# A graph attention layer: where the row of chunk maxima is scanned, carried back and taken within its slot

## The diff under test

On TensorE `carry_back` moves from behind `turn_hot(g + 1)` to behind `spread_k(g + 1, 0)`. On VectorE the row scan and the copy to `top` move behind `multiply(g, 1)`, `top_of_from` behind `add_sum(v, 2)`, and `top_of_to` and `shift_scores` behind `reduce(g)`. No instruction is added or removed.

```diff
@@ TensorE
                     if g + 1 < GR:
                         turn_hot(g + 1)
-                    if chunk_begins:
-                        carry_back(g // PER - 1)
                     if v >= 0:
                         sum_v(v, 2)
...
                         spread_k(g + 1, 0, tiles)
                     if chunk_ends:
                         turn_scores(g // PER)
+                    if chunk_begins:
+                        carry_back(g // PER - 1)
                     if v >= 0:
                         sum_v(v, 3)
@@ VectorE
                     if g < GR:
                         multiply(g, 0)
+                    if v >= 0:
+                        add_sum(v, 0, tiles)
+                    if g < GR:
+                        multiply(g, 1)
                     if chunk_begins:
                         scan_rows(g // PER - 1)
                         top_of_both(g // PER - 1)
                     if v >= 0:
-                        add_sum(v, 0, tiles)
-                    if g < GR:
-                        multiply(g, 1)
-                    if v >= 0:
                         add_sum(v, 1, tiles)
-                    if chunk_begins:
-                        top_of_from(g // PER - 1)
                     if g + 2 < GR:
                         build(g + 2)
-                    if chunk_begins:
-                        top_of_to(g // PER - 1)
                     if v >= 0:
                         add_sum(v, 2, tiles)
                     if chunk_begins:
-                        shift_scores(g // PER - 1)
+                        top_of_from(g // PER - 1)
                     if g < GR:
                         reduce(g)
+                    if chunk_begins:
+                        top_of_to(g // PER - 1)
+                        shift_scores(g // PER - 1)
```

## The computation

```python
h = relu(layernorm(x))
q, k, v = h @ Wq.T + bq, h @ Wk.T + bk, h @ Wv.T + bv      # 4 heads of 64
e  = einsum('ehd,ehd->eh', q[src], k[dst]) / 8
m  = segment_max(e, dst);  ex = exp(e - m[dst])
agg = segment_sum(ex / segment_sum(ex, dst)[dst] * v[src], dst)
# gate against a skip projection, layernorm, prelu, added to x;
# the second layer then takes a weighted mean over the edges
```

## Baseline

| | value |
|---|---|
| median of 3 runs | 1292.39 us (1291.54 to 1295.73) |
| profiled execution, its own time | 1292.83 us |
| its span | 1290.9 us |
| mean granted TensorE clock | 0.969 |
| PE (TensorE matmul) busy | 1150.1 us, 89% |
| DVE (VectorE) busy | 1061.4 us, 82% |
| ACT (ScalarE) busy | 885.9 us, 69% |
| POOL (GpSimd) busy | 826.0 us, 64% |

### Its profile

The page is one execution under the profiler, slowest core; times in us unless marked ns, Lnnn a source line. Parts: engine busy times, 40 slices in busy tenths (PEclk is TensorE's granted clock), DMA queues, the critical chain, the costliest instruction groups (busy, mean ns, idle before and its releaser), DMA issues. The chain is left out here.

```text
span 1290.9 us, 22240 instructions
## 1 busy us (share of the span) xinstructions
PE 1150.1 (89%) x5219; PEld 882.6 (68%) x5219; DVE 1061.4 (82%) x2575; ACT 885.9 (69%) x2613; POOL 826.0 (64%) x864
## 2 busy tenths in 40 slices
PE   5897899999999999999988775999999999999995
PEld 4675677777777777777764454678777777777763
DVE  5775699999999999999997896677778767776776
ACT  2232698999899989989994485577767757665620
POOL 4005677777777777777760203777777777777775
PEclk9898999999999999999999887999999999999988
DMA  7125677777777777777763013333333333333353
GB/s 206 51 107 173 191 208 214 213 213 210 215 213 212 213 214 213 211 214 215 212 190 120 0 50 94 107 109 108 112 107 109 107 110 110 108 107 109 109 175 109
DMA packets 78766, 195.69 MB, mean 152 GB/s; under 512 B 15690, under 2 KB 34546, under 8 KB 78644
## 3 DMA queue, kind: packets, MB, share of 16 engines
q0 software_dynamic: 54000, 169.58, 46.5%
q1 hardware_dynamic: 21134, 21.50, 5.3%
q10 hardware_dynamic: 3510, 3.20, 0.7%
HBM read 180.98 MB, written 13.24 MB: 150 GB/s over the span
## 5 line engine op out<-in xcount | busy, mean ns | idle before, releaser
L734 POOL DMA_INDIRECT ring<-qv_tab,v_src x440 | 428.7, 974 | 215.2 <-issue 88.4
L1468 POOL DMA_INDIRECT y_ring<-y_tab,e_idx x381 | 372.5, 978 | 191.2 <-issue 77.7
L795 ACT ACTIVATE ring<-ring 128x65 f32<-128x65 f32 x1720 | 431.7, 335 | 0.0
L1567 PE MATMUL bank<-y_ring,hot 128*128 x880 | 246.2, 400 | 46.6 <-SPq L1491 28.3
L1617 DVE SCALAR_TENSOR_TENSOR kx<-bank,rdeg,kx 128x256 f32 x440 | 212.7, 483 | 84.8 <-PE bank L1567 75.7
L854 PE MATMUL bank<-kx,hotT 128*128 x880 | 235.5, 392 | 39.0 <-ACT hotT L752 37.8
L1548 PE MATMUL bank<-y_parts,src_hot 128*128 128x512 f32 x875 | 266.3, 435 | 0.0
L868 PE MATMUL bank<-ring,hot 128*128 128x265 f32 x880 | 260.0, 394 | 2.9 <-DVE acc L1050 2.4
L1502 ACT ACTIVATE src_hot<-src_off,piece_id 128x640 fp32r<-128x640 f32 x175 | 144.8, 827 | 134.8 <-DVE src_off L1584 83.3
L1567 PEld LDWEIGHTS bank<-y_ring,hot 128*128 128x128 f32 x880 | 164.2, 195 | 100.4 <-issue 72.2
L854 PEld LDWEIGHTS bank<-kx,hotT 128*128 128x128 f32 x880 | 161.1, 191 | 94.3 <-issue 73.6
(11 more groups left out here) (269 smaller groups left out, 970.5 us busy)
## 6 DMA issues: line engine op xcount, KB each, us to landing
ring<-qv_tab,v_src POOLq DMA_INDIRECT x440, 3.8
qv_tab<-qv_out SPq DMA_DIRECT2D x25, 264.0 KB, 2.0
y_ring<-y_tab,e_idx POOLq DMA_INDIRECT x381, 2.8
y_tab<-acc SPq DMA_DIRECT2D x12, 256.0 KB, 2.6
out_dram<-kx ACTq DMA_DIRECT2D x24, 128.0 KB
xs<-in_x_dram SPq DMA_DIRECT2D x4, 640.0 KB, 12.7
kx<-in_x_dram SPq DMA_DIRECT2D x4, 640.0 KB
src_i<-in_src_dram SPq DMA_DIRECT2D x35, 64.0 KB, 2.9
```

The costliest lines, as they stand in the source:

```text
L734: pool.indirect_dma_start(one_step(r, 0, PITCH), None, qv_tab, bass.IndirectOffsetOnAxis(ap=v_src[:, r:r + 1], axis=0)).then_inc(got[r % R ...
L795: A.activation(part, part, ACT.Copy, scale=one_step(r, EX + h, EX + h + 1)).then_inc(scaled, 1)
L1468: pool.indirect_dma_start(y_ring[:, e % RH, :], None, y_tab, bass.IndirectOffsetOnAxis(ap=e_idx[:, e:e + 1], axis=0)).then_inc(y_got[e % R ...
L1567: T_.matmul(bank[r % SB][:, 0:D], hot[:, r % HR, :], y_ring[:, bass.ds(places[r % LOADED], 1), :], start=True, stop=True).then_inc(sums_do ...
```

## Forecast, written ahead of the run

The prediction took TensorE to set the first layer's pace. A loss of 1.1 us less about 0.15 us, 0.95 us a chunk over 21 chunks, gave about +20 us: 1312 us, range 1300 to 1322 us.

## On the chip

Slower: a run takes 1.9% more time than it did.

The changed kernel took 1316.43 us (median of 8 runs, 1314.89 to 1319.72) against 1292.3 us for the kernel before: a ratio of 1.0187, 95% interval 1.0173 to 1.0200, 24.1 us more. The time predicted was 1312 us (1300 to 1322). The profiled execution has a span of 1315.0 us (before: 1290.9) at a mean granted TensorE clock of 0.971 (before: 0.969); from 200 to 660 us the granted clock is 1.00 in both, so the clock has no part in the loss.

What follows compares the result with a forecast made beforehand.

Steps and rivals of the forecast that it cites:

- Step 1: First layer: TensorE sets the pace; removing VectorE's row-scan wait, 14.8 us over 22 chunks, mostly yields idle time elsewhere.
- The prediction's strongest case against itself: VectorE sets the pace, its 14.8 us wait goes: about 1278 us; chance of faster by over 0.3%: 0.07.
- Step 2: Chunk's first slot: VectorE's `diff` is ready near 405.8, not 403.74, about 2.0 us later, for ScalarE's exponentials.
- Step 3: ScalarE's next one-hot copy, behind the exponentials with 0.85 us slack, comes about 1.1 us later; TensorE waits.
- Step 4: TensorE, first slot: new stop of about 0.3 us before `spread_k`; about 0.15 us of semaphore stops around `carry_back` go.
- Step 5: Whole kernel: 1.1 us less about 0.15 is 0.95 us a chunk, times 21 chunks about +20 us.

Runs made afterwards that it cites:

- the repaired kernel: Changed kernel with reduce behind shift_scores and carry_back ahead of spread_k(g+1, 0): 1305.89 us, ratio 1.0094 against the kernel before.

## Afterwards

### Why the prediction was right, and where its terms were off

**The outcome and its cause.** The kernel went from 1292.3 to 1316.4 us because TensorE, which sets the pace of the first layer, loses 0.58 us in the first and 0.47 us in the second slot of every chunk (5 slots, 22 chunks). Two things do it. `carry_back`, two small products, no longer fills the time in which ScalarE copies the one-hots, so TensorE stops there; with only the order of VectorE's last operations put right this stays, 0.58 us a chunk and 1307.2 us in all. And the maxima now reach VectorE behind `spread_k`, and the subtraction comes behind the 1.2 us reduction, so ScalarE exponentiates 2.0 us later, copies the next one-hots 1.07 us later in the second slot, and TensorE waits for them. The prediction gave 1312 us (1300 to 1322), 20 us more, by the same chain.

**Step 1: TensorE sets the pace, and VectorE's wait before the row scan, 14.8 us, is worth nothing.** It held. With VectorE's new grouping kept, so that this wait was gone, and with the products of `carry_back` put back ahead of `spread_k`, the reduction behind the subtraction, and one gather in twenty left out, the kernel took 1295.2 us beside 1295.2 us for the kernel before. The prediction's strongest case against itself, 1278 us, is answered by this run. What the step left unseen is that GpSimd's gathers stand directly behind TensorE: 20 x 1.26 us is 25.2 us of a chunk's 25.56 us, one of the 20 is a long one of 1.26 instead of 0.96 us, and the row of gathers had 0.8 us of idle time in 460. They do not set the pace (without one in twenty the kernel before took 1296.0 us, ratio 1.0005 with 0.9991 to 1.0018), but by this estimate a change could have given at most 0.4 us a chunk, 8 us in all, before running into them, and hardly anything with the long gathers as they are.

**Step 2: the subtraction comes about 2.0 us later, and so do the exponentials.** Right. They start 5.07 us after the transposition of the slot (417.33 less 412.26) where it was 3.07 us (403.78 less 400.71). ScalarE waits 41.6 us in all for `diff`, 1.9 us a chunk; it was 1.5 us in all. The products of `carry_back` end 3.22 us after the transposition (415.48 less 412.26), where the forecast had 3.2 (403.9 less 400.71); behind them stand `top_of_from` 0.24, `reduce` 1.21, and two operations of 0.23 and 0.24 us.

**Step 3: ScalarE has 0.85 us of slack, the rest reaches TensorE in the next slot.** Right as a mechanism: the copy at 418.84 starts with no idle time before it, 6.58 us after the first slot's transposition instead of 5.51 (406.22 less 400.71), and TensorE's stop rises from 0.31 to 0.69 us. The kernel before, with nothing changed but the last maximum and the subtraction moved behind the reduction, took 1301.9 us, ratio 1.0066 (1.0049 to 1.0082), with TensorE's order untouched. With these two put ahead of the reduction in the changed kernel, it took 1307.2 us and the second slot was 5.26 us again. The Trainium skill, TensorE: Matmul & The Clock Gate, section Architectural detail, says that VectorE's and ScalarE's queues are strictly first in, first out. The trace agrees: at 417.33 ScalarE takes up the exponentials, at 417.88 four scalings of value rows and only at 418.84 the copy, though the turned one-hots that this needs were there at 418.31 (417.71 plus 0.60).

**Step 4: the first slot gains a stop of 0.3 us, less 0.15 us for semaphore stops that go.** This is the term that was mis-sized: 0.15 us forecast, 0.58 us measured (5.45 against 4.87 us). The 0.31 us idle time in the row is not the whole price of a stop. These lines of the kernel before show it, the first slot (no stop) and the second, where the spreading product starts at 406.94 after a stop of 0.31 us:

```profile
401.24 0.29 PEld L899 LDWEIGHTS bank<-passed_on,ones 1*128 1x128 f32 x2 [0.17 <-issue]
...
401.96 0.71 PE L868 MATMUL bank<-ring,hot 128*128 128x265 f32 x2
...
402.51 1.03 PE L854 MATMUL bank<-kx,hotT 128*128 x4
...
403.82 1.03 PE L854 MATMUL bank<-kx,hotT 128*128 x4
...
406.02 0.61 PE L868 MATMUL bank<-ring,hot 128*128 128x265 f32 x2
...
408.35 1.03 PE L854 MATMUL bank<-kx,hotT 128*128 x4
```

From the summing product (L868) to the spreading one (L854) it is 0.55 us without the stop and 0.92 us with it, and from that to the next spreading one 1.31 and 1.41 us: a stop of 0.31 us costs 0.47 us. The rest is that `carry_back` is dearer in its new place. Between two spreading products it makes 2.34 us (413.62 to 415.96) out of 1.41, 0.93 us; between the transposition and the summing product it made 1.25 us (400.71 to 401.96) out of 0.44 (405.58 to 406.02), 0.81 us. The two differences add up to 0.59 us. The stops around `carry_back`, which were to go, did not: TensorE's weight load sits idle 0.33 us before the first of its two products, 7.0 us in all over 21 chunks, where it was 0.17 us and 3.4 us in all, and 0.17 us behind them as before. How much of the loss this idle time makes is not settled, as with `carry_back` between `sum_v(v, 2)` and `spread_k` it was 0.35 us and the slot took 4.87 us all the same.

**Step 5: the sum.** TensorE's lateness in the second slot was put at 0.8 us beyond its own 0.3 us and came to 0.47 us beyond 0.58 us. The two come to nearly the same total, 1.1 against 1.05 us, because that total is fixed by ScalarE's chain, 2.0 us late less 0.85 us of slack, as long as TensorE's own lateness is less. Two runs with a part of this fit. With only the subtraction late ScalarE exponentiated 1.2 us later, 0.35 us over its slack, and the second slot lost 0.29 us. With the reduction put last in the changed kernel it was 1.0 us, 0.15 us over, which is less than the 0.58 us that TensorE was late by itself, and the second slot lost nothing. For the same reason the 0.15 us should not have been taken off: 1.1 us is nearer to the 1.05 us measured than the forecast's 0.95 us. The starts of TensorE's transpositions give the whole loss: 2.1 us in the first chunk that carries maxima back (fifth to tenth slot), where both slots lose more, 1.05 us in each of the next 20, which is 20.9 us, and 1.0 us behind the last transposition, where the last chunk's maxima are carried back. Of the 4 us by which the forecast was short, 2 are thus the 0.10 us a chunk between 0.95 and 1.05, and 2 the first and the last chunk.

**What wasn't asked, and shows the coupling.** TensorE's half of the change alone took 1323.8 us and VectorE's half alone 1303.9 us. The regrouping on VectorE is a loss by itself and a gain beside TensorE's new order. As the traces read, that is because it saves VectorE a second wait there: VectorE waits 44.3 us for the carried maxima and the row scan with TensorE's half alone, 30.7 us with both halves.

### What to carry to other kernels

Before work is moved later on one engine, follow what it releases to the next in-order engine and see what stands behind it there: here a subtraction moved behind a 1.2 us reduction held back a copy that has nothing to do with it. Small work that sits in a wait of the engine that sets the pace is cheap where it is; moved out, it leaves the stop open, here 0.47 us for one of 0.31 us, and costs its own time in the new place. A wait on an engine that does not set the pace is worth nothing, and the check for it is to take it away at no price, as in the run that did so and gained 0.0%. Busy time does not tell which engine that is: from 200 to 660 us of the kernel before VectorE was busy 439.8 us and TensorE 428.5 us.

Before a repair is judged, count how near the other engines are to their own limit. GpSimd issued gathers back to back in the kernel before without one wait that showed, and the kernel with both faults repaired took 12.8 us more than the one before until one gather in twenty was left out, and then the same time.

### What the runs showed of the hardware

A gather that GpSimd issues takes 0.96 us by itself, and up to 1.5 us when it begins while VectorE builds one-hots, a `tensor_tensor` of two SBUF operands that takes 0.68 us. A pair from the kernel before:

```profile
416.88 0.68 DVE L960 TENSOR_TENSOR hot<-iota_f,v_loc 128x512 f32<-128x512 f32 x1
...
417.13 1.27 POOL L734 DMA_INDIRECT ring<-qv_tab,v_src  x1 [0.30 <-PE bank L868]
```

The gather ends at 418.40, 0.84 us after the build's end at 417.56, and so do those of 1.27 and 1.21 us at 411.57 and 416.93 in the repaired kernel (0.83 and 0.84 us). This holds throughout. In the traces of the ten kernels here, 380 gathers between 200 and 660 us began inside a build, at least 0.03 us after its start; each ended 0.83 us after the build's end or 0.96 us after its own start, whichever was later, within 0.014 us. So a gather that begins late in a build is hardly held: in the changed kernel 49 began in one and 32 took over 1.05 us. Of 977 gathers that began while VectorE multiplied q rows by spread keys (L969: also a `tensor_tensor` of 128x512 and 0.68 us, but with one operand in PSUM) and not in a build, none was long. That it is the build that holds them is thus told by the timing alone; no run here took it away. The Trainium skill, SBUF — State Buffer, section Who interferes with whom, says that a `tensor_tensor` with both inputs in SBUF contends with GpSimd's reads, which the trace agrees with; it also tells of a probe in which `tensor_tensor` did not hold up DMAs issued from GpSimd. Here it does, by 0.25 to 0.31 us in these three pairs, and the measurement decides.

How often the two fall together depends on their phase: a reordering that left every duration alone raised the long gathers from 18 to 52, and with them the time by 12.8 us. Why the repaired kernel keeps falling into that phase was not settled.
